# C's remainder and z's bias on TensorE, and B and C products moved between GpSimd and VectorE

### What does this kernel compute?

```python
# x: (4, 1024, 128); INNER 256, D_STATE 16, DT_RANK 64, 8 experts of width 256, top 2
xn = x * rsqrt(mean(x * x) + 1e-6) * norm_scale
u, z = split(xn @ in_proj_w + in_proj_b)
u = silu(causal_conv1d(u, conv_kernel) + conv_bias)
dt = clip(softplus((u @ dt_in_w + dt_in_b) @ dt_out_w + dt_out_b + dt_bias), 0.001, 0.1)
b, c = tanh(u @ b_proj_w + b_proj_b), tanh(u @ c_proj_w + c_proj_b)
h_t = exp(dt_t * a) * h_{t-1} + (dt_t * u_t) * b_t           # 16 states a channel
y = sum_over_states(h * c) + u * d
attn = x + (y * silu(z)) @ out_proj_w + out_proj_b
# around it: x = x + layernorm(attn(layernorm(x)))
#            x = x + layernorm(experts(layernorm(x)))        # 8 experts, two a token
```

### What was edited?

Five parts. (1) C minus its bf16 part is formed by TensorE in a PSUM bank (`C_REST`, the bank of z) rather than by GpSimd in SBUF, and its later parts are split off earlier. (2) z's bias is added by a second matmul in PSUM; z is no longer copied to SBUF, tanh and SiLU read PSUM, half by half. (3) `POOL_C` has four steps in place of three; VectorE makes the half products of seven states rather than eight. (4) The last four B products are VectorE's. (5) The addition of epsilon goes to VectorE for two of the norms, and the transposed input of the experts is taken out of PSUM in two pieces.

```diff
-    VECTOR_HALF = tuple(range(0, states, 2))
-    POOL_C = (3, 7, 11)
+    VECTOR_HALF = (0, 2, 4, 6, 8, 12, 14)
+    POOL_C = (2, 5, 8, 11)
+    OWN_DB = 4
...
+        EPS_ON_VECTOR = ("r", "o")
+        C_REST = GB
... sync engine: the C rows of POOL_C
-            sp.wait_ge(u_done, 2 * H - 1)
+            sp.wait_ge(z_done, H)
... GpSimd
-                gp.tensor_tensor(c_rest[:, :], bcT[OWN][:, :], c3[:, :], ALU.subtract).then_inc(c_left, 1)
+            gp.tensor_scalar(minus_ident[:, :], first("ident"), -1.0, 1.0, ALU.mult, ALU.mult).then_inc(minus_ready, 1)
-            for n in range(STEPS):
+            for n in range(STEPS - OWN_DB):
... ScalarE
-            def z_half(h):
-                act.wait_ge(z_done, h + 1)
-                act.wait_ge(u2_ready, 2 * H)
-                ac.activation(half(zf, h), z_at[h], ACT.Identity, bias=rest("bias_z", h, 1)).then_inc(z_taken, 1)
-            def z_tanh(h):
-                act.wait_ge(z_taken, h + 1)
-                ac.activation(half(th_z, h), half(zf, h), ACT.Tanh, scale=0.5).then_inc(z_curved, 1)
+            def z_tanh(h):
+                act.wait_ge(z_done, h + 1)
+                act.wait_ge(u2_ready, 2 * H)
+                ac.activation(half(th_z, h), z_at[h], ACT.Tanh, scale=0.5).then_inc(z_curved, 1)
-                          (9, lambda: squares_dt(OWN, 0)), (9, lambda: squares_dt(OWN, 1)), (14, mid_c),
-                          (12, lambda: z_half(0)), (12, lambda: z_tanh(0)), (13, lambda: z_half(1)), (13, lambda: z_tanh(1))]
+                          (9, lambda: squares_dt(OWN, 0)), (9, lambda: squares_dt(OWN, 1)), (8, mid_c),
+                          (10, lambda: z_tanh(0)), (12, lambda: z_tanh(1))]
... TensorE
+            pe.wait_ge(c_high, 1)
+            mm(C_REST, first("ident"), bcT[OWN][:, :], start=True, stop=False)
+            pe.wait_ge(minus_ready, 1)
+            mm(C_REST, minus_ident[:, :], c3[:, :], start=False, stop=True).then_inc(c_left, 1)
-                pe.wait_ge(bc_taken, 2) if h == 0 else pe.wait_ge(z_taken, 1)
-                mm(z_at[h], first("win", inner + h * P, P), xnT_tokens(OWN), start=True, stop=True).then_inc(z_done, 1)
+                pe.wait_ge(c_split, 1) if h == 0 else pe.wait_ge(zs2_ready, 1)
+                mm(z_at[h], first("win", inner + h * P, P), xnT_tokens(OWN), start=True, stop=False)
+                mm(z_at[h], trow[0:taps + 1, 2 * inner + 2 * T + h * P:2 * inner + 2 * T + (h + 1) * P],
+                   trow[0:taps + 1, 2 * inner + T:2 * inner + 2 * T], start=False, stop=True).then_inc(z_done, 1)
... VectorE
+                if kind in EPS_ON_VECTOR:
+                    dve.wait_ge(stats_done[kind], i + 1)
+                    ve.tensor_scalar(rs[kind][i][:, 0:n], variances(kind, i), LN_EPS, 1.0, ALU.add, ALU.mult).then_inc(var_done[kind], 1)
-                ve.scalar_tensor_tensor(zs2[:, :], th_z[:, :], 1.0, zf[:, :], ALU.add, ALU.mult).then_inc(zs2_ready, 1)
+            def silu_z(h):
+                dve.wait_ge(z_curved, h + 1)
+                ve.scalar_tensor_tensor(half(zs2, h), half(th_z, h), 1.0, z_at[h], ALU.add, ALU.mult).then_inc(zs2_ready, 1)
-                          (10, lambda: dt_of(OWN, 0)), (10, lambda: dt_of(OWN, 1)), (13, silu_z), (13, dtu_own), (13, low_c)]
+                          (10, lambda: dt_of(OWN, 0)), (10, lambda: dt_of(OWN, 1)), (9, low_c),
+                          (11, lambda: silu_z(0)), (13, lambda: silu_z(1)), (13, dtu_own)]
+            def own_product(n):
+                j, s = divmod(n, states)
+                dve.wait_ge(b_loaded(s), 32)
+                ve.tensor_tensor(halves(flat_db(n))[:, :, 1:], of_sub(dtu[OWN], j),
+                                 part(b_bc[:, s * T:(s + 1) * T], j).unsqueeze(1).to_broadcast([P, H, SUB[j]]),
+                                 ALU.mult).then_inc(db_own, 1)
+                dve.wait_ge(db_own, n - STEPS + OWN_DB + 1)
... scan(n)
-                dve.wait_ge(db_done, n + 1)
+                if n < STEPS - OWN_DB:
+                    dve.wait_ge(db_done, n + 1)
+                else:
+                    own_product(n)
```

More of the change, by code:

```diff
@@ L107, in mamba_moe @@
         gates = sb("gates", W)
-        trow = sb("trow", 2 * inner + 2 * T)
+        trow = sb("trow", 3 * inner + 2 * T)
         cbias = sb("cbias", inner, rows=taps + 1)
@@ L150, in mamba_moe @@
         x0b = sb("x0b", T)
-        c_rest = sb("c_rest", T)
+        spread_ones = sb("spread_ones", P)
+        minus_ident = sb("minus_ident", P, BF16)
         c_mid = sb("c_mid", T, BF16)
@@ L162, in mamba_moe @@
         hc = sb("hc", HC * SW[0])
-        tap_row, tap_ones = gates[:, 0:taps * inner], c_rest[:, 0:P]
+        tap_row, tap_ones = gates[:, 0:taps * inner], spread_ones[:, :]
         u_plain = hs[:, 0:T + HALO]
@@ L223, in mamba_moe @@
         dtu_second = sem("dtu_second")
+        minus_ready, db_own = sem("minus_ready"), sem("db_own")
         c_high, c_left, c_mids, c_split = (sem(n) for n in ("c_high", "c_left", "c_mids", "c_split"))
@@ L226, in mamba_moe @@
         warm_ready, table_loaded, last_open = sem("warm_ready"), sem("table_loaded"), sem("last_open")
-        z_curved = sem("z_curved")
-        z_done, z_taken, zs2_ready, ud_ready = (sem(n) for n in ("z_done", "z_taken", "zs2_ready", "ud_ready"))
+        z_done, z_curved, zs2_ready, ud_ready = (sem(n) for n in ("z_done", "z_curved", "zs2_ready", "ud_ready"))
         b_stored = [sem(f"b_stored{c}") for c in range(2)]
@@ L299, in product, with variances @@
             return hc[:, n % HC * SW[0]:n % HC * SW[0] + SW[n // states]]
+        def variances(kind, i):
+            return mv[kind][i][:, :].rearrange("p (t k) -> p t k", k=2)[:, :, 1]
         def on_vector(n):
@@ L348, in hidden, with xT_of @@
             return half(HT, k)[:, 0:SUB[j]]
+        def xT_of(t):
+            return tile(CHAIN, t) if t < 2 else tile(GB, t - 2)
         def yT_of(t):
@@ L439, in rstd @@
             def rstd(kind, i, n, rms=False, plain=True):
-                var = mv[kind][i][:, :].rearrange("p (t k) -> p t k", k=2)[:, :, 1]
+                var = variances(kind, i)
                 out_rs = rs[kind][i]
[L443 to L448, removed]
+                if kind not in EPS_ON_VECTOR:
+                    pool.wait_ge(stats_done[kind], i + 1)
+                    if plain:
+                        last = gp.tensor_scalar(out_rs[:, 0:n], var, 1.0, LN_EPS, ALU.mult, ALU.add)
+                    if rms:
+                        last = gp.tensor_scalar(out_rs[:, n:2 * n], var, 1.0 + RMS_EPS, RMS_EPS * LN_EPS, ALU.mult, ALU.add)
+                    last.then_inc(var_done[kind], 1)
                 used = out_rs[:, 0 if plain else n:2 * n if rms else n]
@@ L488, in _ @@
                              ALU.mult, ALU.mult).then_inc(wz_ready, 1)
-            def left_of_c():
-                pool.wait_ge(c_high, 1)
-                gp.tensor_tensor(c_rest[:, :], bcT[OWN][:, :], c3[:, :], ALU.subtract).then_inc(c_left, 1)
+            gp.tensor_scalar(minus_ident[:, :], first("ident"), -1.0, 1.0, ALU.mult, ALU.mult).then_inc(minus_ready, 1)
             pool.wait_ge(x0_ready, 1)
@@ L511, in _ @@
                 last.then_inc(db_pool, 1)
-            left_of_c()
             pool.wait_ge(dtu_ready, 2)
@@ L585, in mid_c @@
                 act.wait_ge(c_left, 1)
-                ac.activation(c_mid[MID_AT:P, :], c_rest[MID_AT:P, :], ACT.Copy,
+                ac.activation(c_mid[MID_AT:P, :], C_REST[MID_AT:P, :], ACT.Copy,
                               scale=rest("mid_sign")[MID_AT:P, :]).then_inc(c_mids, 1)
-            def z_half(h):
+            def z_tanh(h):
                 act.wait_ge(z_done, h + 1)
                 act.wait_ge(u2_ready, 2 * H)
-                ac.activation(half(zf, h), z_at[h], ACT.Identity, bias=rest("bias_z", h, 1)).then_inc(z_taken, 1)
-            def z_tanh(h):
-                act.wait_ge(z_taken, h + 1)
-                ac.activation(half(th_z, h), half(zf, h), ACT.Tanh, scale=0.5).then_inc(z_curved, 1)
+                ac.activation(half(th_z, h), z_at[h], ACT.Tanh, scale=0.5).then_inc(z_curved, 1)
             def skip_u(h):
@@ L680, in take_xn1T @@
             def take_xn1T(j):
-                act.wait_ge(xn1T_done, j + 1)
-                ac.activation(xn1T[j][:, :], CHAIN[:, 0:SUB[j]], ACT.Copy).then_inc(xn1T_taken, 1)
+                ahead = min(ST[j], 2)
+                act.wait_ge(xn1T_done, tiles_to(j) + ahead)
+                last = ac.activation(xn1T[j][:, 0:ahead * P], CHAIN[:, 0:ahead * P], ACT.Copy)
+                for t in range(ahead, ST[j]):
+                    act.wait_ge(xn1T_done, tiles_to(j) + t + 1)
+                    last = ac.activation(tile(xn1T[j], t), xT_of(t), ACT.Copy)
+                last.then_inc(xn1T_taken, 1)
             def exp_logits(j):
@@ L717, in _ @@
                 if n == 1:
-                    act.wait_ge(z_taken, H)
+                    act.wait_ge(zs2_ready, H)
```

(21 more changed lines are left out.)

### What does the profiler show before the change?

The page is one execution under the profiler, slowest core; times in us unless marked ns, Lnnn a source line. Parts: engine busy times, 40 slices in busy tenths (PEclk is TensorE's granted clock), DMA queues, the critical chain, the costliest instruction groups (busy, mean ns, idle before and its releaser), DMA issues.

```text
span 153.0 us, 2610 instructions; the slowest of 8 cores (151.6 to 153.0 us)
## 1 busy us (share of the span) xinstructions
PE 105.8 (69%) x478; PEld 67.0 (44%) x478; DVE 131.0 (86%) x306; ACT 91.9 (60%) x221; POOL 92.7 (61%) x92
## 2 busy tenths in 40 slices
PE   5989899973770050027647496867969999999960
PEld 1343333320310010006446383856538778879850
DVE  2598968799999899999989999997899888377852
ACT  3049458396999989845558655637548873432320
POOL 4309130399999985899999999999303000030282
PEclk9999999999555555555556755599999999999997
DMA  3730007999970998611200013230000000000002
GB/s 78 165 129 0 2 9 130 354 281 289 317 286 7 260 301 293 251 14 53 90 2 0 0 37 64 62 117 2 2 0 0 4 2 0 0 0 4 0 4 69
DMA packets 6252, 14.07 MB, mean 92 GB/s; under 512 B 422, under 2 KB 4390, under 8 KB 5212
## 3 DMA queue, kind: packets, MB, share of 16 engines
q1 hardware_dynamic: 6236, 13.91, 30.7%
HBM read 13.54 MB, written 0.36 MB: 91 GB/s over the span
## 4 chain that ended last, share of the span: by engine, by line
PE 27%; DVE 21%; issue 20%; ACT 14%; POOL 8%; DMA 6%; DVEq 1%; ACTq 1%; POOLq 1%; SPq 0%
DVE hs L1145 9%; PE HT L901 7%; PE G L913 5%; DMA b_bc<-b_rows 5%; PE Y L745 4%; POOL db L539 4%; ACT Y L666 3%; DVE hc L1158 3%; PE HT L803 2%; DVE db L1128 2%; ACT G L666 2%; PE Y L755 2%; POOL acc L458 2%; ACT CB L666 2%; PE G L789 1%
## 5 line engine op out<-in xcount | busy, mean ns | idle before, releaser
L745 PE MATMUL Y<-fw,hc 128*128 128x128 f32 x128 | 26.4, 354 | 6.4 <-POOL hc L523 5.5
L539 POOL TENSOR_TENSOR db<-dtu,b_bc 128x768 f32<-128x768 f32 x16 | 28.9, 1844 | 2.5 <-DVE dtu L1094 2.5
L745 PEld LDWEIGHTS Y<-fw,hc 128*128 128x128 f32 x128 | 21.2, 187 | 10.9 <-issue 9.6
L509 POOL TENSOR_TENSOR db<-dtu,b_bc 128x1024 f32<-128x1024 f32 x8 | 18.9, 2359 | 0.5 <-DVE db L1128 0.5
L901 PE MATMUL HT<-xn1T,w_sb 128*128 128x384 f32 (+1 forms) x64 | 16.7, 383 | 0.5 <-ACT xn1T L682 0.5
L833 PE MATMUL G<-c,onehot 128*128 128x384 bf16 (+1 forms) x10 | 4.3, 425 | 15.7 <-DVE db L1128 8.0
L506 POOL TENSOR_TENSOR db<-dtu,b_bc 128x512 f32<-128x512 f32 x8 | 10.2, 1272 | 7.8 <-DMA b_bc<-b_rows 7.8
L1145 DVE TENSOR_TENSOR_SCAN hs<-HT,db 128x770 f32<-128x770 f32 x8 | 14.0, 1754 | 0.4 <-POOL hc L523 0.4
L1145 DVE TENSOR_TENSOR_SCAN hs<-G,db 128x770 f32<-128x770 f32 x8 | 13.9, 1743 | 0.0
L703 ACT ACTIVATE hT<-HT 128x384 f32<-128x384 f32 x16 | 7.9, 491 | 9.3 <-PE HT L901 9.3
L913 PE MATMUL G<-w_sb,hT 128*128 128x128 f32 x96 | 13.0, 278 | 0.3 <-DVE acc L1249 0.3
(11 more groups left out here) (190 smaller groups left out, 270.9 us busy)
## 6 DMA issues: line engine op xcount, KB each, us to landing
b_bc<-b_rows SPq DMA_DIRECT2D x6, 1024.0 KB, 10.1
b_bc<-b_rows SPq DMA_DIRECT2D x4, 512.0 KB, 7.0
w_sb<-w SPq DMA_DIRECT2D x2, 1024.0 KB, 20.0
trow<-c_rows SPq DMA_DIRECT2D x3, 192.0 KB, 9.2
rw<-rest_w SPq DMA_DIRECT2D x1, 513.5 KB, 6.6
dtu<-c_rows SPq DMA_DIRECT2D x1, 512.0 KB, 11.0
u_own<-c_rows SPq DMA_DIRECT2D x1, 512.0 KB, 15.1
fw<-first_w SPq DMA_DIRECT2D x1, 327.0 KB, 4.7
```

Source lines behind the costliest of these rows:

```text
L509: last = gp.tensor_tensor(halves(big(db, s)), halves(dtu[BEFORE][:, :]), b_bc[:, s * T:(s + 1) * T].unsqueeze(1).to_broadcast([P, H, T]), ...
L539: gp.tensor_tensor(halves(flat_db(n))[:, :, 1:], of_sub(dtu[OWN], j), part(b_bc[:, s * T:(s + 1) * T], j).unsqueeze(1).to_broadcast([P, H, ...
L745: return mm(dst, src, first("ident"), start=start, stop=stop, is_transpose=True)
```

### What were the times without the change?

| what | us |
| --- | --- |
| three timed executions | 155.19, 161.0, 160.98 |
| profiled execution: time / span | 154.58 / 153.0 |
| spans of the 8 cores | 151.6 to 153.0 |
| VectorE busy / share of the span | 131.0 / 86% |
| TensorE matmul busy / share | 105.8 / 69% |
| GpSimd busy / share | 92.7 / 61% |
| ScalarE busy / share | 91.9 / 60% |

### Did it help?

Change in run time: +5.4%.

The changed kernel takes 163.57 and 163.07 us, the kernel before 155.19 and 154.71: a ratio of 1.054, 95% interval 1.044 to 1.064.

What follows compares the result with a forecast made beforehand. VectorE, fed by ScalarE's decay rows, was taken as the limit before the scans, VectorE and GpSimd running close in them. 155.2 + 4.4 + 1.0 + 0.5 - 0.6 was given as about 160.7 us, range 156.5 to 164.5.

Steps and rivals of the forecast that it cites:

- +4.4: Stage summing the shares of the tokens before: the first scan starts some 4.4 us later, stalls less savings.
- +1.0: Scan steps: GpSimd's later start and extra C product, less VectorE's saved C product and wait, cost +1 us.
- +0.5: Last tokens: the four B products on VectorE lie mostly behind TensorE's experts and cost 0.5 us.
- -0.6: Norms: the variance step taken from GpSimd's chains gives back 0.6 us or so.
- A half's round is 4.1 us: z on TensorE, before the first scan: two 512-column f32 products at 2.05 us each make 4.1 us per half.
- VectorE stalls 2.1 and 3.4 us: Before the first scan: VectorE waits 2.1 us in z's half 0 and 3.4 in half 1 for decay rows.
- One half product less gives 0.69, SiLU 0.4: Before the first scan: VectorE saves 0.69 us by one half product less and about 0.4 of SiLU.
- C's rows might land late: Scan steps: a C row landing late would add to the delay of GpSimd's products; no size given.

### Why the prediction named the right stall and summed it too small

The forecast was slower, 160.7 us against 155.2, with 156.5 to 164.5 as its range. The kernel takes 163.1 to 163.6 us, 8.4 more than before and not 5.5; the median of all four timed executions, 165.4, lies beyond the range. (The forecast's own terms, +4.4, +1.0, +0.5 and -0.6, add up to 5.3, which is 160.5 and not 160.7.) The main cause is the one named: ScalarE, in program order, stands at the tanh of each half of z until two 512-column f32 products have ended, and VectorE runs out of decay rows. Shown: with z's handling alone put back, the stage up to the first scan took 33.97 us rather than 40.56 (34.39 before), the kernel 1.007 of before; with every matmul kept and only tanh and SiLU taken later in program order, 35.63 us and 1.011. That z's first half starts behind the split of C, in the bank that they share, is part of it: with C's remainder alone put back on GpSimd the stage was 2.88 us shorter, and of the two long waits only the second half's was left.

The Trainium skill, page "TensorE: Matmul & The Clock Gate", section "Architectural detail: the array is 16× 32×32, not 1× 128×128", states that ScalarE's and VectorE's queues are strictly first in, first out, and that TensorE can pull weight loads ahead of matmuls. The trace agrees: ScalarE idles 4.10 and 4.53 us ahead of the tanh while decay rows that need nothing from z stand behind it.

Point by point:

- *A half's round is 4.1 us, for the bias matmul costs as much as z's own.* Right: 2.05 and 2.07 us. Without the bias matmuls the stage was 4.12 us shorter, 2.06 a round.
- *VectorE stalls 2.1 and 3.4 us.* Small by 0.8: 2.49 and 3.80. From the split of C, or the first SiLU, to the share that waits 5.63 us pass, where 5.4 were forecast; VectorE's own work meanwhile took 3.14 and 1.83 us, where 3.3 and 2.0 were.
- *One half product less gives 0.69, SiLU 0.4.* This step failed for the half product. VectorE came earlier to decay rows and squares that ScalarE had not written, and waited 0.64 and 0.63 us where the kernel before waits 0.46 once. With the half product, and the other moved products, put back the stage took 40.61 us against 40.56: it saved nothing. ScalarE also makes one of C's copies ahead of those squares now: with C's remainder and copies back at their old places the two waits were 0.53 and 0.43 us, so the early copy has some 0.3 of the 1.27. With the 0.8 above, these unforeseen 0.8 us of waits make most of the first stage's miss: +4.4 was forecast, +6.17 measured.
- *In the scans +1.0, as GpSimd starts late and has one more C product.* Right: +1.18, with a longest wait of 1.18 us for the first of GpSimd's C products. That C's rows might land late did not come true: they were issued at 68.56 us, landed in 3.1 (median), and GpSimd came to them at 81.77. Both reasons count about alike. In the changed kernel dt*u, which GpSimd's B products need, starts 3.58 us ahead of the first scan, before it 4.48. With three C products and the short lead (moved products put back) the scans took 34.82 us, 0.52 more than before; with four and a lead of 4.48 (C's remainder put back) 34.95, 0.65 more. With tanh and SiLU taken later the lead was 4.93, and all four cost nothing: 34.12.
- *Four B products of the last tokens on VectorE, +0.5, as they hide behind TensorE's experts.* This step failed: they cost 1.3 us. The stage of the experts grew by 1.65, and all of it came back with the products and epsilon put back (34.09). Against that run each of the four delays the scans by 0.5 to 0.6 us, 2.24 in all, as VectorE waits 0.17 for each product on top of its 0.41. TensorE, which was to hide them, waits for the last two products of the scan: from one expert's first layer to the next second layer 2.95 us pass, and 1.73 before; up to the last experts everything is then 1.29 later. The rows of the changed kernel, own B product, scan, C products, TensorE, and those of TensorE before:

```profile
135.76 0.41 DVE L1157 TENSOR_TENSOR db_last<-dtu,b_bc 128x256 f32<-128x256 f32 x1
...
135.90 1.46 PE L915 MATMUL HT<-xn1T,w_sb 128*128 128x384 f32 x4
...
136.34 0.70 DVE L1174 TENSOR_TENSOR_SCAN hs<-early,db_last 128x258 f32<-128x258 f32 x1 [0.17 <-DVE db_last L1157]
...
136.95 0.40 DVE L1187 TENSOR_TENSOR hc<-hs,u_own 128x256 f32<-128x256 f32 x1
...
138.05 0.41 DVE L1187 TENSOR_TENSOR hc<-hs,u_own 128x256 f32<-128x256 f32 x1
...
138.61 0.41 PE L753 MATMUL Y<-fw,hc 128*128 128x128 f32 x2 [0.70 <-DVE hc L1187]
...
138.85 1.58 PE L927 MATMUL G<-w_sb,hT 128*128 128x128 f32 x12
```

```profile
128.27 1.46 PE L901 MATMUL HT<-xn1T,w_sb 128*128 128x384 f32 x4
129.56 0.60 PE L745 MATMUL Y<-fw,hc 128*128 128x128 f32 x4
130.00 1.50 PE L913 MATMUL G<-w_sb,hT 128*128 128x128 f32 x12
```

- *Epsilon on VectorE gives back some 0.6.* This step failed in sign: it costs some 0.5. VectorE takes the step in line, and in the traces everything from the scan behind it is 0.35 us later than with epsilon back on GpSimd; up to the first expert product 13.93 us pass, and 13.58 there. In the norm behind the experts of the first 384 tokens it delays VectorE's step on an expert's output, and TensorE waits 0.70 us for that step, 0.34 with epsilon on GpSimd: this is the rest of the 1.65 us above. Only the tail gained, 5.37 against 5.56, so 0.35 + 0.36 - 0.19.

So the mechanism of the main loss stands, and the sum was short in three terms: the first stage by 1.8 us, the late B products by about 0.8, epsilon by about 1.1.

### What carries over to other kernels?

Before an operand is moved to PSUM or TensorE, ask where its reader stands in its engine's program order and what stands behind that reader: a wait that TensorE could afford (it was busy for 18.2 of the 40.9 us of this stage) became a wait of the engine that feeds the bottleneck, and taking three instructions later in program order gave back 5.8 us without touching the work. A saving on the bottleneck engine counts only if its feeder is ahead: with ScalarE just behind, a half product less bought nothing that could be measured (40.56 us, and 40.61 with it). Engines that look idle in a stage's average, or work "behind" another engine, still need their slack read at the last handover, where 1.6 us of products cost 1.3.

### What did the runs show of the hardware?

The matmul over five rows takes as long as that over 128 (2.07 and 2.05 us for 512 columns of f32, granted clock at 5 tenths, the 1.2 GHz level). The Trainium skill, page "TensorE: Matmul & The Clock Gate", section "Why this matters for your kernels", says the same of a single matmul over 32 rows, that it takes the time of one over 128; the rows here agree, at five.

Not expected: how much an operation on three elements a partition delays VectorE. In the changed kernel the next scan starts 1.01 us after the aggregation, though the epsilon step itself takes 0.17; in the kernel before it starts 0.30 us after it (109.16 to 109.46). Of the difference 0.42 us is idle time for which the profile shows no releaser; what it is stays open.

```profile
116.19 0.31 DVE L965 BATCH_NORM_AGGREGATE mv_r<-st_r 128x2 f32<-128x6 f32 x3
...
116.61 0.17 DVE L969 TENSOR_SCALAR rs_r<-mv_r 128x3 f32<-128x3 f32 x1
...
117.20 0.70 DVE L1174 TENSOR_TENSOR_SCAN hs<-early,db_last 128x258 f32<-128x258 f32 x1 [0.42 <-issue]
```
